# Relation products of a graph layer by Strassen's scheme, with 75 of 330 edge columns scattered by DMA and a third of the edge weights gathered earlier

### What does this kernel compute?

```python
src = concatenate([edge_index[0], loops]); dst = concatenate([edge_index[1], loops])   # attention, twice
x = layernorm(x + combined @ Wu + bu)
seg = edge_type * n + dst                                   # 34 relations
mean = segment_sum(x[src], seg) / max(count, 1)
h1 = einsum('rni,rio->no', mean, W_rel) + x @ W_root + b_rgcn
xw = h1 @ W_gcn
out = segment_sum(xw[src] * norm, dst) + xw * dinv**2 + b_gcn
x = layernorm(x + out)
```

### Which lines change?

Two relations are now one step of 35 products in place of twenty half-width ones. The node tiles are paired (n and n + 5) as the two row blocks of a 2x2 matrix, the contraction is cut in two blocks of three chunks, and the output columns in two blocks of 192 for each of the two relations side by side (384 columns). Strassen's scheme (in Winograd's form) needs seven block products for each tile pair, nine matmuls each. Sums of x blocks are made once, ahead of the stage; GpSimd makes four sums of weight blocks in every step; TensorE accumulates in place in one bank what several outputs share, ScalarE evicts after four of the seven products and VectorE adds the other three. The maximum over partitions is a TensorE spread of the 128 maxima followed by a VectorE reduction. The root weight is the 35th step, done in the tail. The counts matrix is stored to DRAM and loaded again in the tail, as its memory is used by the x blocks.

In the head, 75 of the 330 columns of edges are put in place by indirect DMA writes of GpSimd to DRAM and read back, instead of by one-hot products. The 1/count of the edges of 30 of the 90 units is gathered during the attention; the other 60 units keep their place in the first half.

```diff
+        pay = view(scatV, [SCAT, 2], F32, EP)                       # SCAT = 75
 ...
+            for c in range(SCAT):                                   # GpSimd
+                nc.gpsimd.indirect_dma_start(
+                    out=placed_dram, out_offset=bass.IndirectOffsetOnAxis(ap=place[:, c:c + 1], axis=0),
+                    in_=pay[:, c, :], in_offset=None).then_inc(edges_placed, 16)
 ...
-            with dve.Fori(0, EC // NL) as i:
+            with dve.Fori(0, (EC - SCAT) // NL) as i:
 ...
+            dve.wait_ge(rel_inv_stored, 32)
+            second, whole = src_s[:, :], idx_y[:, 0:ET]
+            after(nc.vector.scalar_tensor_tensor(whole, bank[0][:, 0:ET], -1.0, placed[:, :, 0], ALU.add, ALU.add))
 ...
+            for e in range(EARLY):                                  # GpSimd, EARLY = 30 units
 ...
+                    nc.gpsimd.indirect_dma_start(
+                        out=w_s[:, k:k + 1], out_offset=None, in_=w_dram,
 ...
-            def product(n, c, acc):
-                for k in range(KT):
-                    nc.tensor.matmul(acc, xh, w_hi[c][:, k, :], start=(k == 0), stop=False)
-                    nc.tensor.matmul(acc, xh, w_lo[c][:, k, :], start=False, stop=False)
-                    ins = nc.tensor.matmul(acc, xl, w_hi[c][:, k, :], start=False, stop=(k == KT - 1))
+            def product(s, m, t):
+                a, o = A_OF[m], slice(t * P, (t + 1) * P)
+                P_bank, Q_bank, R_bank = BANKS[t]
+                acc = bank[{1: P_bank, 6: P_bank, 5: P_bank, 3: P_bank, 7: Q_bank, 4: Q_bank, 2: R_bank}[m]][:, 0:CH]
+                for k in range(KH):                                 # KH = 3
+                    nc.tensor.matmul(acc, h, w_hi[m - 1][:, k, :], start=fresh and k == 0, stop=False,
+                    nc.tensor.matmul(acc, h, w_lo[m - 1][:, k, :], start=False, stop=False, skip_group_check=True)
+                    ins = nc.tensor.matmul(acc, l, w_hi[m - 1][:, k, :], start=False, stop=k == KH - 1,
 ...
+            def one_step(q, i, edges):                              # TensorE, PAIRS = 17 for each half
+                m1(s, 0)
+                m1(s, 1)
+                m7(s, 0)
+                m7(s, 1)
+                if edges:
+                    edge_sum(q - 1, i, PER, 0)
+                m6(s, 0)
+                m6(s, 1)
+                m2(s, 0)
+                m2(s, 1)
+                m5(s, 0)
 ...
+                m1(s, 4)
+                m7(s, 4)
+                m6(s, 4)
+                m2(s, 4)
+                m5(s, 4)
+                if edges:
+                    edge_sum(q - 1, i, PER, 5)
+                m4(s, 4)
+                m3(s, 4)
 ...
+            def m6(s, t):
+                weights(s, 6)
+                copied(s, 1, t)                                     # ScalarE has evicted product 1
+                product(s, 6, t)
+            def m3(s, t):
+                weights(s, 3)
+                added(s, 5, t)                                      # VectorE has added product 5
+                product(s, 3, t)
 ...
+            def spread_max(s, at):
+                nc.tensor.matmul(spread[at], wtop[:, 0:1].broadcast_to([P, P]), ident[:, :], start=True, stop=True,
 ...
+            def t3(q, i):                                           # GpSimd, 128x1152 each
+                nc.gpsimd.tensor_tensor(X1, B22, B12, ALU.subtract).then_inc(t_done, 1)
+            def t1_t2(q, i):
+                nc.gpsimd.tensor_tensor(B12, B12, B11, ALU.subtract).then_inc(t_done, 1)
+                nc.gpsimd.tensor_tensor(X2, B22, B12, ALU.subtract).then_inc(t_done, 1)
+            def t4(q, i):
+                nc.gpsimd.tensor_tensor(B11, B21, X2, ALU.subtract).then_inc(t_done, 1)
 ...
+            def evict(s, m, t, half, c, scale, y):                  # ScalarE, m = 1, 7, 6, 3
+                nc.scalar.activation(y[half][:, :, c * CQ:(c + 1) * CQ], acc, ACT.Copy, scale=scale).then_inc(r_copied, 1)
+            def add_out(s, m, t, half, c, y):                       # VectorE, m = 2, 5, 4
+                nc.vector.scalar_tensor_tensor(to, acc, winv[:, 0:1], to, ALU.mult, ALU.add).then_inc(r_added, 1)
 ...
+            def low(q, i, m, block):                                # VectorE, seven a step, 128x1152
+                nc.vector.scalar_tensor_tensor(by_rel(w_lo[m - 1]), block, wscale[:, 0:1], by_rel(w_hi[m - 1]),
 ...
+            for u in range(ROOT_UNITS):                             # the tail, ROOT_UNITS = 40
+                for m, t in root_slots(u):
+                    MAKE[m](STEPS - 1, t)
+                tail_sum(0, UNITS, u)
```

More of the change, by code:

```diff
@@ L236, in program @@
[L236 to L242, removed]
@@ L243, in program @@
-        assert M0 + NT * D * 4 + UT * CH * 4 <= V0 + VSIZE and M0 + (KT + 1) * D * 4 + D * 4 <= V0 + VSIZE
+        HT, KH, CQ, MT = NT // 2, KT // 2, CH // 2, NT // 2 * P
+        TB, WS = 2 * KH * CQ * 4, 2 * KH * CH * 2
+        sums_at = 0
+        xt_at = 15872
+        yt_at = xt_at + 4 * D * 4
+        x1T_at = yt_at + 2 * D * 4
+        comb_at = 46592
+        raw_at = comb_at + 7 * KH * MT * 4 + 1024
+        X1_at = raw_at + 2 * KT * CH * 4
+        wuo_at = X1_at + TB + 4 * WS
+        slot_at = [X1_at + TB + i * WS for i in range(4)] + [wuo_at + H2 * D * 4 + i * WS for i in range(3)]
@@ new lines, in program @@
+        X2_at = V0 + VSIZE - TB
+        graw_at = slot_at[-1] + WS + 512
+        y_at, hs0_at = 0, HT * 4 * CH * 4
+        assert 8 * KH * P * 4 <= xt_at and x1T_at + 4 * D * 4 <= comb_at and raw_at >= H0
+        assert wuo_at >= M0 and wuo_at + H2 * D * 4 <= V0 and slot_at[-1] + WS <= V0 + 2 * D * 4
+        assert hs0_at + NT * CH * 4 <= comb_at and graw_at + 2 * UT * CH * 4 <= X2_at
+        xt = [view(xt_at + i * D * 4, [D]) for i in range(4)]
+        XB = len(xt)
+        yt = [view(yt_at + i * D * 4, [D]) for i in range(2)]
@@ new lines, in program @@
+        hs = [view(at, [NT, CH]) for at in (hs0_at, raw_at)]
+        hs_flat = [view(at, [NT * CH]) for at in (hs0_at, raw_at)]
+        HK = KT // HALVES
+        share_at = raw_at + NT * CH * 4
+        Wg = view(y_at, [KT, D])
+        cT_late = view(comb_at, [NT, N])
+        share = view(share_at, [NT, D])
+        uT = view(share_at + NT * D * 4, [HK, N])
+        ot = [view(graw_at + i * D * 4, [D]) for i in range(2)]
+        x1t = [view(graw_at + (2 + i) * D * 4, [D]) for i in range(2)]
@@ L246, in program @@
+        tail_rows = graw + [view(y_at + KT * D * 4 + i * CH * 4, [CH]) for i in range(2 * UT)]
+        tail_oh = [view(X2_at + i * P * 4, [P]) for i in range(2 * UT)]
+        assert share_at + NT * D * 4 + HK * N * 4 <= slot_at[-1] + WS and 2 * UT * P * 4 <= TB
+        assert NT * N * 4 <= 7 * KH * MT * 4 and KT * D * 4 == 3 * 4 * CH * 4
+        assert KT * D * 4 + 2 * UT * CH * 4 == hs0_at and 4 * D * 4 <= 2 * UT * CH * 4
         idx_loaded, w1_loaded, w2_loaded, vec_loaded = (sem(n) for n in (
@@ L392, in program, with step @@
                  ("x", range(8, NT)), ("cT", range(CT_EARLY, NT))]
-        CHAIN = 5
+        CHAIN = 6
         FREE = 2
         assert UT % FREE == 0
[L398 to L412, removed]
+        assert UNITS % IDXB == 0 and PER % IDXB == 0
+        spread = [bank[0][:, 0:P], bank[SUMS][:, 0:P]]
+        def step(q, i):
+            return i + q * PAIRS
         def unit(q, i, m, c):
-            return i * m + (c + q * UNITS), c % 2, i * (m // 2) + (c // 2 + q * (UNITS // 2))
+            return i * m + (c + q * UNITS), c % 2, i * (m // 2) + (c // 2 + (q + 1) * (UNITS // 2))
         def tail_slot(i, m, c, t):
@@ L509, in _ @@
             sp.dma_start(row_a[:, :], b_gcn.partition_broadcast(P)).then_inc(row_loaded, 16)
+            sp.wait_ge(x1_lo, 7 * HT)
             for n in range(NT):
-                sp.dma_start(hs[:, n, :], b_rgcn.partition_broadcast(P)).then_inc(hs_set, 16)
-            for i in range(YB):
+                sp.dma_start(hs[0][:, n, :], b_rgcn[0:CH].partition_broadcast(P)).then_inc(hs_set, 16)
+            for i in range(HT):
                 sp.dma_start(credit_dram[i:i + 1, :], ones[0:1, 0:16]).then_inc(y_stored[i], 16)
[L517 to L522, removed]
+            y_rows = [v.rearrange("(r n) c -> n r c", n=N) for v in y_dram]
@@ new lines, in store, with bottom, top @@
+            def store(q, i, half, t):
+                n = half * HT + t
+                sp.dma_start(y_rows[q][n * P:n * P + rows(n), bass.ds(i * 2, 2), :], ybuf[t][half][0:rows(n)])\
+                    .then_inc(y_stored[t], 16)
+            def bottom(q, i, t):
+                sp.wait_ge(r_added, step(q, i) * ADDS + (ADDED[4, t] + ADDS))
+                store(q, i, 1, t)
+            def top(q, i, t):
+                sp.wait_ge(r_copied, step(q, i) * COPIES + (COPIED[3, t] + COPIES))
+                store(q, i, 0, t)
+                if t < 4:
+                    store(q, i, 0, t - 1)
@@ L524, in _, with one_step @@
+            def one_step(q, i, next_q, next_i):
```

(212 more changed lines are left out.)

793 lines of the change are left out of this document (475 added, 318 removed).

### What did one profiled run look like?

How to read it: one execution, slowest core, us unless ns; L and a number is a source line. 1 busy time by engine, 2 the same in 40 slices (tenths; PEclk the granted TensorE clock), 3 DMA queues, 4 the chain that set the end, 5 groups by cost and what they waited for, 6 DMA issues and landing times. The chain is left out here.

```text
span 3689.4 us, 64427 instructions
## 1 busy us (share of the span) xinstructions
PE 3449.9 (94%) x18811; PEld 2177.9 (59%) x18811; DVE 1759.3 (48%) x4137; ACT 1334.6 (36%) x2493; POOL 1219.8 (33%) x1373
## 2 busy tenths in 40 slices
PE   6989988867799999999999999999999998889998
PEld 3544457866466666666666666666666665444545
DVE  8999995857622221111223445544554432443324
ACT  2977735626222222222223444444444432000010
POOL 0000000000155544444402344434443312777771
PEclk9999999978899999999999999999999999999999
DMA  2010010001533333333334455555544544555551
GB/s 86 1 39 0 0 65 17 1 2 32 160 106 105 116 103 105 103 105 103 111 111 139 150 170 173 159 152 167 173 160 151 167 127 135 156 157 157 158 135 54
DMA packets 227147, 397.59 MB, mean 108 GB/s; under 512 B 39186, under 2 KB 179473, under 8 KB 227072
## 3 DMA queue, kind: packets, MB, share of 16 engines
q1 hardware_dynamic: 167226, 253.52, 20.3%
q0 software_dynamic: 57600, 141.81, 14.4%
q10 hardware_dynamic: 2246, 1.29, 0.1%
HBM read 254.24 MB, written 142.25 MB: 107 GB/s over the span
## 5 line engine op out<-in xcount | busy, mean ns | idle before, releaser
L1705 PE MATMUL bank<-arena 128*128 128x384 f16 (+1 forms) x4200 | 1372.5, 327 | 1.4 <-ACT arena L914 1.2
L1706 PE MATMUL bank<-arena 128*128 128x384 f16 (+1 forms) x4200 | 1371.2, 326 | 0.0
L1707 PE MATMUL bank<-arena 128*128 128x384 f16 (+1 forms) x4200 | 1371.2, 326 | 0.0
L914 ACT ACTIVATE arena<-bank,winv 128x384 f32<-128x384 f32 (+1 forms) x680 | 391.4, 581 | 1278.5 <-PE bank L1707 1259.8
L1705 PEld LDWEIGHTS bank<-arena 128*128 128x128 f16 (+2 forms) x4200 | 422.5, 101 | 274.2 <-issue 16.7
L1707 PEld LDWEIGHTS bank<-arena 128*128 128x128 f16 (+2 forms) x4200 | 422.5, 101 | 261.6 <-issue 1.7
L1706 PEld LDWEIGHTS bank<-arena 128*128 128x128 f16 (+2 forms) x4200 | 422.8, 101 | 259.2 <-issue 6.5
L606 POOL DMA_INDIRECT arena<-y_half,idx_now x360 | 402.5, 1118 | 144.7 <-issue 115.1
L590 POOL DMA_INDIRECT w_now<-rel_inv_dram,idx_now x360 | 370.9, 1030 | 155.7 <-issue 87.4
L1339 DVE TENSOR_TENSOR arena<-arena,bank 128x384 f32 x180 | 99.8, 555 | 625.7 <-PE bank L1685 384.0
L620 POOL DMA_INDIRECT arena<-y_half,idx_now x360 | 343.1, 953 | 131.6 <-issue 115.1
(11 more groups left out here) (220 smaller groups left out, 3645.5 us busy)
## 6 DMA issues: line engine op xcount, KB each, us to landing
y_half<-arena SPq DMA_DIRECT2D x612, 192.0 KB
arena<-in_L_gnn_W_rel_dram SPq DMA_DIRECT2D x68, 1152.0 KB, 7.8
arena<-y_half,idx_now POOLq DMA_INDIRECT x720, 3.5
y_half<-arena SPq DMA_DIRECT2D x68, 147.0 KB
w_now<-rel_inv_dram,idx_now POOLq DMA_INDIRECT x360, 2.7
arena<-in_x_dram SPq DMA_DIRECT2D x10, 384.0 KB, 7.3
arena<-in_L_gnn_b_rgcn_dram SPq DMA_DIRECT2D x10, 384.0 KB, 9.2
xu_dram<-arena SPq DMA_DIRECT2D x9, 384.0 KB, 2.6
```

What stands on the lines that cost most here:

```text
L914: nc.scalar.activation(to, bank[n % RB][0:r, 0:CH], ACT.Copy, scale=winv[0:r, c:c + 1]).then_inc(r_copied, 1)
L1705: nc.tensor.matmul(acc, xh, w_hi[c][:, k, :], start=(k == 0), stop=False)
L1706: nc.tensor.matmul(acc, xh, w_lo[c][:, k, :], start=False, stop=False)
L1707: ins = nc.tensor.matmul(acc, xl, w_hi[c][:, k, :], start=False, stop=(k == KT - 1))
```

### How long did it take before?

| what | value |
|---|---|
| time, median of 3 | 3693.85 us (3691.42 to 3696.22) |
| the profiled execution's own time | 3691.3 us |
| its span in the profile | 3689.4 us |
| TensorE busy | 3449.9 us, 94% |
| VectorE busy | 1759.3 us, 48% |
| ScalarE busy | 1334.6 us, 36% |
| GpSimd busy | 1219.8 us, 33% |
| mean granted TensorE clock | 0.976 of full speed |

### Faster or slower?

The kernel now needs 4.3% less time.

The changed kernel takes 3534.28 us (median of four runs, 3530.85 to 3540.21) against 3693.04 us for the kernel before beside it: a ratio of 0.9571, 95% interval 0.9554 to 0.9587, 159 us faster. The profiled execution took 3531.94 us, with a span of 3530.2 us.

The account below looks back on a forecast made before the run. The prediction took TensorE's matmul count to bound the relation stage. Its terms, 248 - 50 (waits) - 13 (x blocks) + 42 (head) - 5 (tail) = 222 us off 3,694, gave 3,470 us, range 3,410 to 3,545.

Parts of the forecast that it names:

- the waits: Relation stage: TensorE waits in order for evictions and additions, closely in the lone fifth tile pair; 1.5 us a step, 50 us.
- the head: Sort of edge columns: 75 columns fewer at 658 ns of VectorE each save 49 us, of which 42 us are kept.
- the x stage: Ahead of the relation stage: preparing the x blocks delays that stage's start by about 13 us.
- the tail: End of the kernel: stays with GpSimd's gathers and takes the root products inside; 5 us allowed for its start.
- The main cause: Relation stage, bound by TensorE: 11,430 matmuls in place of 12,960 at 162 ns each, worth up to 248 us.
- what might hold every step at 70 us: Relation stage, strongest way to slower: handoffs and GpSimd's weight sums hold steps at about 70 us, not 54; some 3,950 us; slower 0.05.
- the earlier weight gathers: Weight gathers moved earlier: claimed to lie off the path, with no time counted for them.
- the spread maximum: Maximum over partitions by a TensorE spread: claimed to lie off the path, with no time counted for it.

### Why the prediction came out as it did

The forecast was 3,470 us, in a range of 3,410 to 3,545; the kernel took 3,534 us, faster as forecast but near the slow end. The sum was 222 us off, and 159 came. All four other terms missed to the slow side, the waits by 29 us, the head by 26, the x stage by 8 and the tail by 1, and the time lies within the range by 11 us thanks to the width of the range, not to the sum.

**The main cause held.** The forecast said that TensorE bounds the relation stage and that 34 steps of 315 matmuls in place of 68 of 180 save up to 248 us. The change is faster because Strassen's scheme leaves out one of eight block products in a stage in which TensorE has no slack. Computing one product of the seven twice, with everything else as changed, gave 193 us back (3,726.9 us): a step then took 58.7 us, the old pair 58.5, the changed step 52.1.

**The charge for waits was too small.** The forecast took 1.5 us a step, 50 us in all, for in-order waits on evictions and additions, closest in the lone fifth tile pair. The stage gave 169 us, so 79 were missing from 248. In plain steps the place was right and the size too large: 0.66 us in the fifth pair. In 14 steps with edges 3.0 us were lost each. Set matmul by matmul against the same kernel with GpSimd's weight sums cut to a sixth of their width, 1.1 us of that are lost at the first edge sum, whose rows arrived late, 0.5 at the products behind it, which wait for ScalarE's evictions, and 1.3 at the fourth edge sum, whose VectorE work came late. The first step with edge sums lost 11 us: TensorE waited 5.7 us for its first rows, and the granted clock fell to 1.2 GHz within that pause and stayed there for 10.2 us. The first step lost 16 us: its first eviction waited for five small DMA writes behind ten bias loads, TensorE paused 11 us, and its granted clock fell to 1.2 GHz within the pause and stayed there for 13.7 us. Those writes issued first, the first step took 53.8 in place of 67.6 us and the kernel 3,525.7 us.

**What the forecast did not see: GpSimd's sums stop VectorE and hold back the gathers.** It named the weight sums, beside the handoffs, only as what might hold every step at 70 us. It counted 46 us of VectorE work in a step with edges beside 59 of TensorE and said it fits. The work was sized well: with GpSimd's four weight sums cut to a sixth of their width VectorE is busy 307 of 400 us, 46 us a step. At full width it was 330 of 400, about 52 us, as VectorE stands still beside the sums: the float16 one-hots took 2.15 us on average beside a sum and 0.28 us elsewhere, the weights' low parts 2.32 and 1.41 us. The narrow sums brought the kernel to 3,473.8 us, 60 us less, with steps of 51.4 and 59.9 us and no gap on TensorE. So the sums cost nearly all that the steps lost, apart from the first step and the first with edge sums, which still took 66.7 and 69.1 us. In plain steps the trace shows the low part beside the fourth sum as the cause. In steps with edges the traces show two paths. The 1.3 us at the fourth edge sum come through VectorE. The 1.1 us at the first, and the 0.5 behind it, come through GpSimd's own time: its fourth sum ends later, and the gathers behind it start 3.7 us ahead of the next step in place of 5.6. No run separates the two. A float32 form of the one-hots with two SBUF tiles was blocked as well (3,545.0 us).

The operations that were not slowed beside a sum are VectorE's reductions of the weights (1.35 against 1.34 us) and its additions from a bank (0.62 against 0.61). The Trainium skill, page "SBUF — State Buffer", section "Who interferes with whom", has this rule: VectorE and GpSimd share one SBUF port pair, held for a whole instruction; a VectorE instruction takes part if it runs in a two-port mode or has two SBUF inputs while GpSimd reads SBUF, and one with a single SBUF input outside those modes does not. The traces agree: the one-hots, and every form with two SBUF tiles that met a running sum, waited for its end, and the reductions and the additions from a bank did not.

**The head's saving was mis-sized.** The forecast took 658 ns of VectorE for a sorted column, the sum of two durations (330 and 328), hence 49 us for 75 columns and 42 kept. In the trace of the kernel before consecutive columns start 446 ns apart, since the durations of neighbouring instructions overlap. With 75 columns left out and nothing written in their place the sort ended 32 us earlier than with all 330. The indirect writes, forecast as free, stretched the other 255 columns from about 450 to 511 ns, 14 us. The rest, some 17 us, is what the runs show: with all 330 columns sorted again the kernel took 3,550.4 us, 16 more.

**The smaller terms.** The x stage was charged 13 us and lost 21: VectorE is busy 83 of its 93 us, and its 35 subtractions of 128x384 take 971 ns each on average, 1.42 us where they start beside one of GpSimd's sums of x blocks and 0.55 elsewhere; the last seven take 8.5 us while TensorE waits. The tail was charged 5 us and lost 6. No run changed the earlier weight gathers or the spread maximum alone, but the traces agree that both are off the path: from the end of the sort to the x stage, where those gathers lie, it took 683 us against 684 before, and with the narrow sums, and the spread maximum in every step, TensorE has no gap in the plain steps behind the first.

### What carries over to other kernels?

Where TensorE has no slack, a matmul left out is worth its interval, and what comes back of it in new waits is found by comparing the length of each step with its matmuls times their interval. Before work is moved to an idle GpSimd, look at which VectorE operations run beside it: a sum of 2.6 us there can stop operations of 0.3 us here, in steps whose average load looks harmless, and it holds back the gathers that GpSimd issues behind it. The price of a repeated operation is read from the distance between starts, not from its duration.

### What was not expected of the hardware?

- A VectorE one-hot of 0.28 us took up to 2.65 us beside a GpSimd sum. The second and third sums, each of which began while a VectorE operation of 0.6 us with two SBUF inputs ran, took 3.0 us against 2.63 for the first.
- GpSimd's indirect writes of 125 rows of 8 bytes, issued every 1.6 us or so, slowed VectorE's float16 one-hots of the sort by 14%; its indirect gathers beside the float16 one-hots of the relation stage did not (0.28 us with and without).
